# Carrying residual, moments, probability and token number in the routed rows, and letting the expert tiles finish and scatter them

## The edit

A routed row grows from 256 to 260 numbers: the unnormalized residual, its mean, its reciprocal deviation, the probability and the token number. An expert tile is loaded by an indirect DMA on GpSimd, normalized by VectorE, and loaded a second time for its residual. VectorE multiplies the down result by the probability and adds the residual; GpSimd scatters the rows by token number, straight to the output after the second stage, and to `x1` in DRAM after the first, from which SyncE reloads `x`. The gathers and joins in the Griffin-like stage and `finish` go. The rooms of `slots_in` are filled with `zeros` beforehand, in place of `slots_out` and of the tails. The weight loads and scalings of the Griffin-like stage become pieces, three to a tile, between the tile's GpSimd instructions.

```diff
-        def sp_load(sp, s):
-            sp.wait_ge(xT_ps, after(s))
-            row = sp.value_load(rows[0:1, bass.ds(s, 1)], min_val=0, max_val=E * ROOM - 1)
-            sp.dma_start(xin[:, :], slots_in[bass.ds(row * P, P), :]).then_inc(xin_loaded, 16)
         def pe_x(pe, s):
-            pe.wait_ge(xin_loaded, after(s * 16 + 16))
+            pe.wait_ge(xs_done, after(s + 1))
             pe.wait_ge(xT_done, after(s))
...
-        def act_down(act, s):
-            act.wait_ge(y_ps, after(s + 1))
-            act.wait_ge(y_stored, after(s * 16))
-            act.activation(yout[:, :], b[4][:, 0:D], ACT.Copy).then_inc(y_done, 1)
-            wait_apart(act, waits_passed_a, y_done, after(s + 1))
-            act.dma_start(slots_out[bass.ds(s * P, P), :], yout[:, :]).then_inc(y_stored, 16)
+        def dve_x(v, s):
+            v.wait_ge(xin_loaded, s * 16 + 16)
+            v.wait_ge(xT_ps, after(s))
+            v.tensor_scalar(xs[:, :], xin[:, 0:D], xin[:, MEAN:MEAN + 1], xin[:, RSTD:RSTD + 1], ALU.subtract,
+                            ALU.mult).then_inc(xs_done, 1)
         def dve_up(v, s, between=lambda: None):
+            dve_x(v, s + 1)
             v.wait_ge(sg_done, after(s + 1))
...
             v.tensor_tensor(h[:, :], sg[:, :], b[2][:, :], ALU.mult).then_inc(h_done, 1)
+            between()
             v.wait_ge(hT_ps, after(s + 1))
+            v.wait_ge(y_ps, after(s))
             v.tensor_copy(hT[:, :, :].rearrange("p k t -> p (k t)"), b[3][:, :]).then_inc(hT_done, 1)
+        def dve_down(v, s):
+            v.wait_ge(y_ps, after(s + 1))
+            v.wait_ge(xres_loaded, s * 16 + 16)
+            if not isinstance(s, int) or s:
+                v.wait_ge(y_stored, s * 16)
+            v.tensor_copy(token[:, :], xres[:, ID:ID + 1]).then_inc(y_done, 1)
+            v.scalar_tensor_tensor(out=yout[:, :], in0=b[4][:, 0:D], scalar=xres[:, PROB:PROB + 1], in1=xres[:, 0:D],
+                                   op0=ALU.mult, op1=ALU.add).then_inc(y_done, 1)
+        def pool_load(g, s):
+            g.wait_ge(xs_done, after(s))
+            g.tensor_copy(rows_now[0][:, :], rows[:, bass.ds(s, 1)]).then_inc(picked, 1)
+            wait_apart(g, waits_passed_g, picked, after(s + 1))
+            g.indirect_dma_start(xin[:, :], None, slots_in[:, :], bass.IndirectOffsetOnAxis(rows_now[0][:, 0:1], 0)).then_inc(
+                xin_loaded, 16)
+        def pool_load_again(g, s):
+            g.wait_ge(y_done, after(s * 2))
+            g.tensor_copy(rows_now[1][:, :], rows[:, bass.ds(s, 1)]).then_inc(picked_again, 1)
+            wait_apart(g, waits_passed_g, picked_again, after(s + 1))
+            g.indirect_dma_start(xres[:, :], None, slots_in[:, :], bass.IndirectOffsetOnAxis(rows_now[1][:, 0:1], 0)).then_inc(
+                xres_loaded, 16)
+        def pool_tile(g, s):
+            pool_load(g, s + 2)
+            wait_apart(g, waits_passed_g, y_done, after(s * 2 + 2))
+            g.indirect_dma_start(dst, bass.IndirectOffsetOnAxis(token[:, 0:1], 0), yout[:, :], None).then_inc(y_stored, 16)
+            pool_load_again(g, s + 1)
...
             def _(g):
+                g.wait_ge(r["scattered"][rows_from], 32 * NS)
+                pool_load(g, 0)
+                pool_load_again(g, 0)
+                pool_load(g, 1)
                 g.memset(r["cum"][:, :, :], 0.0)
-                if prepare:
-                    prepare(g)
...
+                early = -(-len(prepare) // PIECES)
+                assert early <= NT
+                for s in range(early):
+                    pool_tile(g, s)
+                    for piece in prepare[s * PIECES:(s + 1) * PIECES]:
+                        piece(g)
+                with g.Fori(early, load_count(g)) as s:
+                    pool_tile(g, s)
...
-        def zero_slots(sp):
+        def fill_slots(sp, k):
             sp.wait_ge(zeros_made, 1)
...
+            if k:
+                sp.wait_ge(slots_filled, 32 * k)
+            rooms = slots_in.rearrange("(e t p) d -> p e t d", e=E, p=P)
+            for t in range(2):
+                sp.dma_start(rooms[:, :, 2 * k + t, :], zeros[:, :].unsqueeze(1).to_broadcast([P, E, ROW])).then_inc(slots_filled, 16)
...
+        def load_x1(sp):
+            for s in range(NS):
+                sp.dma_start(x[:, 2 * s:2 * s + 2, :], x1[s * ST:(s + 1) * ST, :].rearrange("(r p) d -> p r d", p=P)).then_inc(
+                    r["x1_in"][s], 16)
...
+        pieces = [*(load_griffin(dst, src) for dst, src in loads), mamba.clear,
+                  *prepare_griffin_weights(gw, len(loads), griffin_loaded, griffin_prepared)]
+        moe_phase(nc, c, w, slots_in, x1[:, :], r, "ra_", "f1_", moe_sems["f1_"], prepare=pieces, then=load_x1)
+        griffin_phase(nc, c, gw, w, x, r, slots_in)
+        moe_phase(nc, c, w, slots_in, out[0, :, :], r, "rg_", "f2_", moe_sems["f2_"])
-def finish(m, x, r, slots_out, out):
-    def pool(g):
-        for t in range(NT):
-            g.indirect_dma_start(gx[:, t, :], None, slots_out[:, :],
-                                 bass.IndirectOffsetOnAxis(r["pos_i"][:, t:t + 1], 0)).then_inc(gathered[t // 2], 16)
...
```

More of the change, by code:

```diff
@@ L37 @@
 MAXT = NT + E + 1
-ROOM = NT + 1
+ROOM = NT
+MEAN, RSTD, PROB, ID = D, D + 1, D + 2, D + 3
+ROW = D + 4
+PIECES = 3
 START = 2
@@ L153, in router_stage @@
 def router_stage(m, c, w, x, r, slots_in, tag, bank, x_wait, pe_wait_x, pe_wait_rank,
-                 last_rows=None, last_rows_free=None, rank_bank=None, rows_of=None, rows_free=None, direct=False):
+                 rank_bank=None, rows_of=None, rows_free=None, direct=False):
     ident, tri_le, ones = c["ident"], c["tri_le"], c["ones"]
     rank_bank = rank_bank or bank
-    is_last = lambda s: isinstance(s, int) and s == NS - 1
-    rows = rows_of or (lambda s: last_rows if is_last(s) else xs)
+    rows = rows_of or (lambda s: xs)
     sb = m.sb
-    stats, mv, rstd, veps = (sb(tag + n, s) for n, s in (
-        ("stats", [P, 2, 6]), ("mv", [P, 2, 2]), ("rstd", [P, 2, 1]), ("veps", [P, 2, 1])))
+    stats, veps = sb(tag + "stats", [P, 2, 6]), sb(tag + "veps", [P, 2, 1])
+    now = [] if direct else [sb(f"{tag}now{q}", [P, 2, ROW]) for q in range(2)]
+    whole = lambda s, q: r["x"][:, 2 * s:2 * s + 2, :] if direct else now[q][:, :, :]
+    moments = lambda s, q: whole(s, q)[:, :, MEAN:RSTD + 1]
+    mean = lambda s, q: whole(s, q)[:, :, MEAN:MEAN + 1]
+    rstd = lambda s, q: whole(s, q)[:, :, RSTD:RSTD + 1]
     xs = None if rows_of else sb(tag + "xs", [P, 2, D])
@@ L177, in router_stage @@
     NR, HOT, PLACE = 11, 7, 8
-    top_of, hot_of, pos_of = (
-        (lambda s, kept=kept, now=now: kept[:, 2 * s:2 * s + 2] if direct else now)
-        for kept, now in ((r["prob"], top[:, :]), (r["onehot"], hot[:, :, :]), (r["pos"], pos[:, :])))
+    top_of = lambda s, q: whole(s, q)[:, :, PROB]
+    hot_of, pos_of = (
+        (lambda s, kept=kept, once=once: kept[:, 2 * s:2 * s + 2] if direct else once)
+        for kept, once in ((r["onehot"], hot[:, :, :]), (r["pos"], pos[:, :])))
     flat = lambda ap: ap.rearrange("p t e -> p (t e)")
@@ L214, in act_R0, with act_logits @@
         for t in range(2):
-            act.activation(rows(s)[:, t, :], x[:, 2 * s + t, :], ACT.Identity, scale=rstd[:, t, :],
+            act.activation(rows(s)[:, t, :], whole(s, q)[:, t, 0:D], ACT.Identity, scale=rstd(s, q)[:, t, :],
                            bias=nmr[:, t:t + 1]).then_inc(xs_done, 1)
-    def act_logits(act, s):
+    def act_logits(act, s, q=0):
         act.wait_ge(logit_ps, after(s + 1))
@@ L315, in pool_R2, with pool_R3, pool_scatter, pool_R4 @@
         g.tensor_tensor(r["cum"][:, 1, :], r["cum"][:, 0, :], hot_of(s)[:, 0, :], ALU.add).then_inc(cum_done, 1)
-    def pool_R3(g, s):
+    def pool_R3(g, s, q=0):
         g.wait_ge(rank_ps, after(s + 1))
         g.tensor_tensor(r["cum"][:, 0, :], r["cum"][:, 1, :], hot_of(s)[:, 1, :], ALU.add).then_inc(cum_done, 1)
+    def pool_scatter(g, s, q=0):
+        wait_apart(g, passed_g, rstd_done, after(s + 1))
+        if not direct:
+            wait_apart(g, passed_g, noted, after(s + 1))
         wait_apart(g, passed_g, step_done, at(s, NR))
         for t in range(2):
-            g.indirect_dma_start(slots_in[:, :], bass.IndirectOffsetOnAxis(pos_i[:, t:t + 1], 0), rows(s)[:, t, :],
-                                 None).then_inc(scattered, 16)
-    def pool_R4(g, s):
+            g.indirect_dma_start(slots_in[:, :], bass.IndirectOffsetOnAxis(pos_i[:, t:t + 1], 0),
+                                 whole(s, q)[:, t, :], None).then_inc(scattered, 16)
+    def pool_R4(g, s, q=0):
         g.wait_ge(scattered, 32 * s + 32)
@@ L334, in router_stage, with group_stage, small @@
             "rank_read": lambda s: at(s, NR, PLACE),
-            "rows_transposed": xsT_ps, "scattered_seen": scatter_seen, "act_logits": act_logits,
+            "rows_transposed": xsT_ps, "scattered_seen": scatter_seen, "now": now, "act_logits": act_logits,
```

(175 more changed lines are left out.)

199 lines of the change are left out of this document (66 added, 133 removed).

## The computation

```python
def _L0_ffn_ref(hidden_states, router_w, gate_w, up_w, down_w):
    x = hidden_states.reshape(-1, hidden_shape[-1])          # layer-normed x
    route = jax.nn.sigmoid(x @ router_w)
    max_ind = jnp.argmax(route, axis=1)
    max_prob = jnp.take_along_axis(route, max_ind[:, None], axis=1)
    for e in range(num_experts):
        mask = (max_ind == e)[:, None]
        h = jax.nn.silu(x @ gate_w[e]) * (x @ up_w[e])
        out = out + jnp.where(mask, h @ down_w[e], 0.0)
    return (out * max_prob).reshape(hidden_shape)

x = x + _L0_attn_a_ref(_layernorm(x, axis=-1), ...)      # Mamba-like
x = x + _L0_ffn_ref(_layernorm(x, axis=-1), ...)         # experts, 1st time
x = x + _L0_attn_b_ref(_layernorm(x, axis=-1), ...)      # Griffin-like
x = x + _L0_ffn_ref(_layernorm(x, axis=-1), ...)         # experts, 2nd time
return x
```

## The kernel as it stood

| What | Value |
|---|---|
| median of 3 runs | 936.6 us |
| profiled execution: its time, its span | 939.08 us, 937.3 us |
| PE, DVE, ACT, POOL busy | 742.0, 436.3, 373.2, 302.0 us |
| 785 to 909 us (second expert stage): PE busy, granted clock | 121.54 of 124.00 us, 0.99 |
| the same stretch: POOL busy | 0.00 us |
| 909 to 937 us: PE busy, POOL busy | 0.00, 15.41 of 28.00 us |
| 250 to 375 us (most of the first expert stage and what precedes it): PE busy, granted clock | 90.48 of 125.00 us, 0.81 |

### One profiled run, no edit

The page is one execution under the profiler, slowest core; times in us unless marked ns, Lnnn a source line. Parts: engine busy times, 40 slices in busy tenths (PEclk is TensorE's granted clock), DMA queues, the critical chain, the costliest instruction groups (busy, mean ns, idle before and its releaser), DMA issues. The chain is left out here.

```text
span 937.3 us, 12755 instructions
## 1 busy us (share of the span) xinstructions
PE 742.0 (79%) x3168; PEld 545.0 (58%) x3169; DVE 436.3 (47%) x1069; ACT 373.2 (40%) x798; POOL 302.0 (32%) x473
## 2 busy tenths in 40 slices
PE   3688899899974399999345898899887938999970
PEld 3575667667653156666233787787766723666640
DVE  3627687777752222222234467676754441222213
ACT  2456567786741112222142553565344311222210
POOL 2125466676662750000124245334521220000005
PEclk9679799999996589999776999999998967999995
DMA  6690511111010711111100000000000020111115
GB/s 195 210 353 3 182 46 57 57 57 38 31 57 11 226 45 45 45 43 42 39 12 12 12 12 23 12 17 17 23 12 1 12 68 28 45 45 45 45 43 176
DMA packets 42173, 57.14 MB, mean 61 GB/s; under 512 B 6665, under 2 KB 32785, under 8 KB 42129
## 3 DMA queue, kind: packets, MB, share of 16 engines
q1 hardware_dynamic: 25776, 35.35, 11.4%
q0 software_dynamic: 4512, 12.61, 4.4%
q10 hardware_dynamic: 11840, 8.68, 3.0%
HBM read 39.39 MB, written 17.24 MB: 60 GB/s over the span
## 5 line engine op out<-in xcount | busy, mean ns | idle before, releaser
L1432 DVE TENSOR_TENSOR f_h<-f_sg,f_b 128x512 f32<-128x512 f32 x42 | 28.9, 688 | 147.0 <-PE f_b L1391 147.0
L1624 PE MATMUL gb<-g_x1nT,g_up_W 128*128 128x256 f32 x384 | 89.6, 391 | 6.0 <-ACT g_x1nT L1720 6.0
L1391 PE MATMUL f_b<-gate,f_xT 128*128 x168 | 89.6, 659 | 3.3 <-ACT f_xT L1412 2.2
L1624 PEld LDWEIGHTS gb<-g_x1nT,g_up_W 128*128 128x128 f32 x384 | 73.9, 196 | 17.8 <-ACT g_x1nT L1720 5.7
L1391 PE MATMUL f_b<-up,f_xT 128*128 x168 | 82.6, 616 | 0.0
L1406 PE MATMUL f_b<-down,f_hT 128*128 x336 | 79.7, 380 | 1.9 <-DVE f_hT L1434 1.9
L1406 PEld LDWEIGHTS f_b<-down,f_hT 128*128 128x128 f32 x336 | 60.6, 190 | 8.8 <-issue 2.4
L933 DVE SCALAR_TENSOR_TENSOR mb<-xpre,conv_w,mb 128x256 f32<-128x256 f32 x144 | 59.8, 481 | 9.6 <-ACT mb L741 9.5
L2128 POOL DMA_INDIRECT gx<-slots_out,pos_i x16 | 15.4, 963 | 144.7 <-DMA slots_out<-f_y 140.1
L1417 ACT ACTIVATE f_sg<-f_b 128x512 f32<-128x512 f32 x42 | 25.1, 597 | 88.8 <-PE f_b L1391 88.8
L1434 DVE COPY f_hT<-f_b 128x512 f32<-128x512 f32 x42 | 29.0, 691 | 67.1 <-PE f_b L1398 67.1
(11 more groups left out here) (340 smaller groups left out, 1541.8 us busy)
## 6 DMA issues: line engine op xcount, KB each, us to landing
down<-csd SPq DMA_DIRECT2D x16, 512.0 KB, 3.8
f_xin<-slots_in SPq DMA_DIRECT2D x46, 128.0 KB, 2.0
slots_out<-f_y ACTq DMA_DIRECT2D x42, 128.0 KB, 1.7
gate<-in_L_ffn_gate_w_dram SPq DMA_DIRECT2D x1, 4096.0 KB, 14.5
up<-in_L_ffn_up_w_dram SPq DMA_DIRECT2D x1, 4096.0 KB, 16.6
slots_out<-zeros SPq DMA_DIRECT2D x1, 3200.0 KB, 14.1
down<-in_L_ffn_down_w_dram SPq DMA_DIRECT2D x1, 3072.0 KB, 15.7
x<-in_L_attn_a_u_dram ACTq DMA_DIRECT2D x4, 512.0 KB, 5.7
```

The lines of the kernel that those rows point to most:

```text
L1391: last = pe.matmul(bank[:, :], xT[:, k, :], w[name][:, bass.ds(ex, 1), k, :].rearrange("p a f -> p (a f)"), start=(k == 0), stop=(k == KD ...
L1432: v.tensor_tensor(h[:, :], sg[:, :], b[2][:, :], ALU.mult).then_inc(h_done, 1)
L1624: last = pe.matmul(up_banks[f % 3][:, half * ST:(half + 1) * ST], w[name][:, k, f * P:(f + 1) * P], x1nT[:, k, :], start=(k == 0), stop=(k ...
```

## Measured

The edit cost 35.7% of the run time.

The kernel takes 1267.41 us (median of 4 runs, 1265.23 to 1268.92) against 936.25 us for the kernel before beside it: ratio 1.3573, 95% interval 1.352 to 1.3626. It is slower, as forecast, but by 331 us where 214 were forecast, and above the stated range of 1075 to 1240.

A forecast was written before the change was run, and what follows sets the result against it. The prediction saw TensorE bounding the expert stages at 5.88 us per tile, then a 10.8 us loop through GpSimd: 937 + 206 (loop) + 30 (weight pieces) - 24 (tail) + 1 = 1150 us, range 1075 to 1240.

The forecast's parts named there:

- The loop: Expert stages: result, scatter, residual reload, input load, transposes and down form one chain through GpSimd; 10.8 us, adding 206 us.
- the weight pieces: First expert stage: 21 weight loads at about 0.8 us and eight scalings inside the loop, about 30 us in all.
- all handovers: Expert loop: all handovers of a tile together, estimated at 0.7 us.
- copy of row numbers, gap, issue of the second load: Expert loop: indirect issues at 1.13 us each; two copies of row numbers estimated at 0.4 us together.
- copy, gap, third issue, landing: Expert loop: third indirect issue at 1.13 us and a landing of 2.98, besides a copy of row numbers.
- this risk: Expert stages: TensorE idles nearly half the time, its granted clock may drop, lengthening down and transposes; only stretches range upward.
- the 1.13 us taken for an issue: Expert loop: each of three indirect issues on GpSimd takes 1.13 us, 3.4 together.
- The tail: Kernel end: the 28 us after the last store go, one scatter of about 4 us replaces them; saves 24.
- the stage borders and the joins: Griffin-like joins mostly off the path; reloading `x` saves perhaps 3 us, slower first loads of two stages cost about 4.

The follow-up runs named there:

- the four runs of the experiments: Changed kernel with: input load one tile further ahead, 980.27 us; two loads exchanged, 1159.02; ten more matmuls per tile, 1300.63; five more, 1244.52.
- the two runs with idle matmuls: Changed kernel plus ten more matmuls per tile without a reader, 1300.63 us; the same with five, 1244.52 us.

## Looking back

### Why the direction was right and the size was not

The main cause of the measured outcome is the place of the input load in GpSimd's order. In the change the load of tile s+2 is issued behind the scatter of tile s-1, which waits for that tile's result, and TensorE needs the loaded tile before it computes the next result. So each tile takes the whole way around, 13.7 us where it took 5.88. With the same load issued one tile further ahead, before the wait, and nothing else altered, the kernel took 980.3 us in place of 1267.4: 287 of the 331 us lost. The granted clock in the second expert stage went from 0.74 to 1.00 and the tile period to 6.4 us. That GpSimd or the indirect transfers would by themselves be too slow is refuted by this run, which keeps every one of these instructions. That the lower clock is the cause is refuted by another: with five idle matmuls added to each tile of the change (1244.5 us), a tile in which the clock held still took 11.9 us.

**The loop was foreseen, its length mis-sized.** The prediction put it at 10.8 us, 4.9 more than before, times 42 tiles: 206 us. It measured 13.7, and the two expert stages lost 297 us to it (339 less the 42 of the weight pieces, below). It closes 19 times in a stage and not 21: from the last row but one to the last it took only 6.4 to 6.5 us. So the count was 38 and not 42, and 38 times the 7.8 us that a turn grew is the 297. The terms, from the timeline of one tile (as forecast they add to 10.74):

| Term | Predicted | Measured | At the full clock |
|---|---|---|---|
| from the finished row to the scatter | 0.7, all handovers | 0.84 | 0.85 |
| issue of the scatter | 1.13 | 1.00 | 0.99 |
| copy of row numbers, gap, issue of the second load | 1.33 | 1.98 | 1.98 |
| copy, gap, third issue, landing | 4.31 | 3.80 | 3.83 |
| normalization | 0.4 | 0.46 | 0.47 |
| transposes, and the gap behind them | 0.38 | 1.09 | 1.04 |
| down, to the next step on VectorE | 1.89 | 4.00 | 2.20 |
| finishing the row | 0.6 | 0.55 | 0.54 |
| sum | 10.8 | 13.7 | 11.9 |

The last column is a tile of the run that added five idle matmuls per tile to the change, one in which the clock held. Of the 2.9 us that were missing, 1.8 are the clock: down was taken at 1.89 us from a trace in which TensorE never rested, and in the loop it rests 4.6 us before the transposes, so that down runs at a granted clock of 0.50, the 1.2 GHz level, and takes 3.78. The prediction named this risk and left it out of the sum. That was the failed step: the pause was in the sum itself, so its effect on the clock belonged there too. Over 38 turns 1.8 us is some 68 us, an estimate from these two tiles; the run with the idle matmuls as a whole took only 23 less than the change, since in the tiles with weight pieces and in some others the clock fell all the same. The other 1.1 us are gaps between engines, above all 0.79 us between each copy of row numbers and the indirect transfer that reads it. Smaller errors went the other way: the landing of an indirect load counts from the start of its issue, not from its end (2.8 us, median of 46), and the 1.13 us taken for an issue was the longest of 16 gathers, the others 0.95 to 0.99.

On the clock the Trainium skill, page "TensorE: Matmul & The Clock Gate", section "HAM oscillation — how this bites in real kernels", says that a wait for a transfer in every tile can drop the clock anew in every tile. The trace agrees: in one tile gate and up run at a granted clock of 1.00 and down at 0.50.

On the transfer the Trainium skill, page "DMA: Bandwidth & Descriptors", section "Anatomy of one DMA — SWDGE (gpsimd) path", gives 2.0 us plus the bytes over 436 GB/s. For a tile of 128 rows of 260 floats, 133 KB, that gives 2.3 us, an estimate. The trace shows 2.8 for the loads and 2.4 for the scatter, so a loop with a fresh load in it starts near 3 us before anything is computed.

**The weight pieces.** 30 us were forecast, as their own time on GpSimd. They cost 42: the eleven tile periods with pieces in the first stage sum to 192.7 us against 150.7 at 13.7 each. In the loop of the change they stand between the result and the input load: with the two loads exchanged, so that the input load stood ahead of them, though still behind the result (1159.0 us in all), the excess was 5.6 us. They are not cheap wherever the loop is short: with the input load one tile further ahead the same eleven periods took 99.7 us, 29 more than eleven at 6.4.

**The tail.** 24 us of saving were forecast, 18.7 came: from the last finished row to the end 10.0 us after, 28.7 before. A residual load for a tile that does not exist is still issued behind the last scatter, and SyncE waits for it at the end; what it costs was not tried.

**The rest.** About 1 us was forecast for the stage borders and the joins, and 8 were measured: -7.4 before the first expert stage and +15.3 between the expert stages. The first may be in part chance: in the four runs of the experiments, which leave that stretch nearly as it is, the first gate matmul came at 313.0 to 316.4 us, against 311.8 in the change and 319.2 before. In the Griffin-like stage TensorE newly waits for the router's normalized rows, 11.5 us in 6 waits where one wait of 3.9 us was before, and the first transposes come 22.6 us after the last finished row, 16.4 before. These two, 13.8 of the 15.3, were read from the traces and not tried.

Together: the traces lie 329 us apart where 214 were forecast, and of the 115 between, 91 are in the loop, 12 in the weight pieces, 5 in the tail and 7 in the rest.

**With the loop open the change is still slower**, by 46 us. By stages the traces give -3 before the first expert stage, +36 in it, of which some 29 come with the weight pieces, +17 between the stages, +10 in the second and -19 in the tail, 41 in all. The period of 6.2 us and more is, by the chain of waits, now set by the second load, which waits for the result through its single buffer. Whether another buffer or moving the pieces would make the change worth its while was not tried.

### What to carry to other kernels

When a load moves to an engine that also handles results, write down that engine's order and ask which wait each issue stands behind: an issue that needs nothing from a result must stand ahead of the wait for it, and one line's place was worth 287 us here. Size the loop with the durations that its instructions will have inside the loop, at the clock that a pause in every turn leaves, and add the gaps between engines, here 0.4 to 0.84 us at four places of the loop. A small saving at the end (19 us) cannot pay for a longer period that is paid 38 times.

### What was not expected of the hardware

- A copy of 128 row numbers on GpSimd takes 0.19 us, but the indirect transfer that reads it starts about 0.8 us after its end, in none of 90 cases sooner than 0.79.
- The clock changes within one tile: 1.00 in gate and up, 0.50 in down, which begins 5.7 us after up has ended; over the whole run the median pass of down took 634 ns against 379 in the two runs with idle matmuls.
- A float32 matmul of 512 columns shows as two passes of 0.437 us; ten of them took 8.75 us.
